# VectorE's order inside a feed-forward chunk: low parts first, the chunk's product second, the other small steps third

### Which function is being tuned?

```python
x = x + 0.5 * _L0_ffn_ref(_layernorm(x))     # f0: 16 experts, 4 of them chosen
x = x + _L0_attn_ref(_layernorm(x))          # at: causal, 16 heads
x = x + 0.5 * _L0_ffn_ref(_layernorm(x))     # f1: as f0
x = x + 0.5 * _L1_ffn_ref(_layernorm(x))     # m0: one expert of 8, with capacity
x = x + _L1_attn_ref(_layernorm(x))          # rg: gated recurrence
x = x + 0.5 * _L1_ffn_ref(_layernorm(x))     # m1: as m0

# _L0_ffn_ref, for tokens xf (n x 128)
scores = sigmoid(xf @ gate_w.T)
sfc = scores + gate_bias
# the two best groups of four by their two best scores; in them the four best experts
topk_w = 2.5 * topk_w / topk_w.sum(-1)
cw = (one_hot(topk_idx, 16) * topk_w[..., None]).sum(1)
hg = einsum('nh,eih->nei', xf, Wg)
hu = einsum('nh,eih->nei', xf, Wu)
y = einsum('nei,ne,ehi->nh', silu(hg) * hu, cw, Wd)
y = y + silu(xf @ Ws_g.T) * (xf @ Ws_u.T) @ Ws_d.T
return x + y

# the router of _L1_ffn_ref, for tokens xt
gates = softmax(xt @ wg)
expert_idx = argmax(gates)
pos = cumsum(one_hot(expert_idx))            # place in the expert's queue
```

### What does the change do?

In both feed-forwards VectorE now makes the steps T, Q and K of a chunk (the low part of a split) first, then the chunk's product, then the rest of its steps. In the second feed-forward the lists `L1_LATER` and that of the next block's router name other chunks. There ScalarE makes the router's exponential behind the chunk's SiLU and no longer ahead of it. That phase has one slot more at its end.

```diff
--- before.py
+++ after.py
@@ -237,7 +237,7 @@
                      (13, "W")]
         L0_LATER = [(-4, "S"), (-3, "A"), (1, "T"), (3, "R"), (4, "r0"), (5, "r1"), (5, "r2"), (6, "r3"), (6, "r4"),
                     (8, "W")]
-        L1_LATER = [(-4, "S"), (-3, "A"), (2, "T"), (4, "R"), (5, "r0"), (5, "r1"), (6, "r2"), (6, "r3"), (7, "r4"),
+        L1_LATER = [(-4, "S"), (-3, "A"), (3, "T"), (5, "R"), (5, "r0"), (6, "r1"), (6, "r2"), (7, "r3"), (7, "r4"),
                     (8, "W")]
         L1_FRONT = [(0, "S"), (2, "A"), (3, "T"), (4, "R1"), (5, "m1"), (6, "C"), (7, "m2"), (7, "m3")]
         front("pre", 0, ST_F0, 0, [(0, "S"), (2, "A"), (3, "T"), (5, "R"),
@@ -285,7 +285,7 @@
             front("f1", NK * (b - 1), ST_F1, b, L1_LATER if b > 1 else
                   [(0, "S"), (1, "A"), (2, "T"), (4, "R"), (5, "r0"), (6, "r1"), (6, "r2"), (7, "r3"), (7, "r4"), (9, "W")])
         for b in range(B - 1):
-            front("f1", NK * b + 12, ST_M0, b, [(0, "S"), (1, "A"), (3, "T"), (4, "R1"), (5, "m1"), (6, "C"), (6, "m2"), (7, "m3")])
+            front("f1", NK * b + 12, ST_M0, b, [(0, "S"), (1, "A"), (3, "T"), (5, "R1"), (6, "m1"), (7, "C"), (7, "m2"), (8, "m3")])
             for j in range(TB):
                 put(*(("f1", NK * b + 21 + j) if b < B - 2 else ("m0", 1)), "D", ST_M0, TB * b + j)
         front("m0", 0, ST_M0, B - 1, L1_FRONT)
@@ -305,7 +305,7 @@
         def beside(key, i):
             return side.get((key, i), ())
 
-        KEYS = [("pre", 11), ("f0", NF + 2), ("at", len(STEPS)), ("f1", NF + 2), ("m0", 8), ("rg", len(RG_ORDER)),
+        KEYS = [("pre", 11), ("f0", NF + 2), ("at", len(STEPS)), ("f1", NF + 3), ("m0", 8), ("rg", len(RG_ORDER)),
                 ("m1", 0)]
 
         nmisc, plan_pe, slots, norms = [], [], [], []
@@ -651,6 +651,12 @@
                 sc.activation(pt[k][:, :, P * (t - k):P * (t - k) + P], src, ACT.Exp,
                               scale=DH ** -0.5).then_inc(exp_done, 1)
 
+            def choice_exp(st, n):
+                bl = router_tiles(st, n)
+                w = bl.stop - bl.start
+                sc.wait_ge(lg_sub, router_step(st, n) + 1)
+                sc.activation(ex[:, 0:w, :], lg[:, 0:w, :], ACT.Exp).then_inc(lg_exp, 1)
+
             def besides(key, i):
                 for name, st, n in beside(key, i):
                     op = (name, st, n)
@@ -685,11 +691,8 @@
                     if name == "FT":
                         sc.wait_ge(misc, at[op] + 1)
                         sc.copy(oh_[:, :], MB).then_inc(o_hi, 1)
-                    if name == "m1":
-                        bl = router_tiles(st, n)
-                        w = bl.stop - bl.start
-                        sc.wait_ge(lg_sub, router_step(st, n) + 1)
-                        sc.activation(ex[:, 0:w, :], lg[:, 0:w, :], ACT.Exp).then_inc(lg_exp, 1)
+                    if name == "m1" and key != "f1":
+                        choice_exp(st, n)
                     if name == "G":
                         sc.wait_ge(rg_mm, n + 1)
                         for k, dst in ((0, rr), (1, ii)):
@@ -751,6 +754,9 @@
                     if key in ("f0", "f1"):
                         if i < NF:
                             silu(int(key[1]), i)
+                        for name, st, n in beside(key, i):
+                            if name == "m1":
+                                choice_exp(st, n)
                     if key == "at":
                         if 0 <= i - P_LAG < NU:
                             exp_unit(i - P_LAG)
@@ -912,9 +918,11 @@
                                     tile_max[g % 2][:, :, :, :].rearrange("p t k h -> p h t k"), X, ALU.max,
                                     negate=True).then_inc(mx_done, 1)
 
-            def besides(key, i):
+            def besides(key, i, urgent=None):
                 for name, st, n in beside(key, i):
                     op = (name, st, n)
+                    if urgent is not None and urgent != (name in ("T", "Q", "K")):
+                        continue
                     if name == "S":
                         if st == ST_F0 and n == 1:
                             v.wait_ge(in_xr, 16)
@@ -1125,7 +1133,13 @@
                 for i in range(count):
                     if key == "at" and i < NU:
                         max_unit(i)
-                    besides(key, i)
+                    if key in ("f0", "f1"):
+                        besides(key, i, True)
+                        if i < NF and (key == "f1" or i >= 4):
+                            mul(int(key[1]), i)
+                        besides(key, i, False)
+                    else:
+                        besides(key, i)
                     if key == "f0" and i == NK:
                         half_in(ST_F0, 0)
                         v.wait_ge(krow_zero, 2)
@@ -1140,8 +1154,6 @@
                         c = slice(1024 * n, 1024 * n + 1024)
                         split_lo(w1l[:, c], stage[:, c], w1h[:, c], 5 + n)
                     if key in ("f0", "f1"):
-                        if i < NF and (key == "f1" or i >= 4):
-                            mul(int(key[1]), i)
                         for n in downs_at(int(key[1]), i):
                             if n % NK == NK - 1:
                                 settle()
```

### Where does the old version spend its time?

The page is one execution under the profiler, slowest core; times in us unless marked ns, Lnnn a source line. Parts: engine busy times, 40 slices in busy tenths (PEclk is TensorE's granted clock), DMA queues, the critical chain, the costliest instruction groups (busy, mean ns, idle before and its releaser), DMA issues. The chain is left out here.

```text
span 616.2 us, 9625 instructions
## 1 busy us (share of the span) xinstructions
PE 522.9 (85%) x3287; PEld 384.8 (62%) x3287; DVE 417.8 (68%) x1239; ACT 259.1 (42%) x451; POOL 218.9 (36%) x239
## 2 busy tenths in 40 slices
PE   4878698998999998899989869789898986768893
PEld 2668596875555654555548758678648934355693
DVE  5697739438786797687636796967548545784581
ACT  4664142314665664566764334532303207320130
POOL 2070624430322232123234352737431631327154
PEclk9889999998999999899999998979999999765997
DMA  6040646623425215132343313213021120111200
GB/s 201 29 134 4 199 136 170 190 77 125 134 79 173 86 63 162 37 97 87 130 161 148 121 36 105 69 54 117 26 66 42 41 85 1 34 41 49 78 28 30
DMA packets 42207, 56.16 MB, mean 91 GB/s; under 512 B 5842, under 2 KB 22768, under 8 KB 41904
## 3 DMA queue, kind: packets, MB, share of 16 engines
q1 hardware_dynamic: 40112, 51.73, 26.8%
q0 software_dynamic: 2048, 3.83, 1.9%
HBM read 40.77 MB, written 15.07 MB: 91 GB/s over the span
## 5 line engine op out<-in xcount | busy, mean ns | idle before, releaser
L906 DVE TENSOR_REDUCE tile_max<-ps 128x4 f32<-128x512 f32 x160 | 101.3, 683 | 27.1 <-PE ps L1274 14.1
L634 ACT ACTIVATE sil<-ps 128x512 f32<-128x512 f32 x72 | 43.0, 598 | 107.8 <-PE ps L1161 107.7
L1159 PE MATMUL ps<-xh,wuh 128*128 128x512 f32 x144 | 65.6, 455 | 15.6 <-DVE pair L893 10.0
L651 ACT ACTIVATE arena_f<-ps 128x512 f32<-128x512 f32 x112 | 61.6, 599 | 30.0 <-PE ps L1290 29.6
L1274 PE MATMUL ps<-arena_r,qrow 128*128 128x512 f32 x160 | 66.7, 429 | 4.2 <-DVE tile_max L906 3.2
L1290 PE MATMUL ps<-arena_r,krow 128*128 128x512 f32 x160 | 69.4, 446 | 1.0 <-issue 0.7
L519 POOL TENSOR_TENSOR xs<-veps,mhalf 128x4 f32<-128x4 f32 x24 | 24.9, 1040 | 121.1 <-DVE veps L797 121.1
L1421 PE MATMUL ps<-maskb,identb 128*128 128x512 bf16 x247 | 61.0, 408 | 6.9 <-ACT mgb L609 5.5
L1161 PE MATMUL ps<-xl,wuh 128*128 128x512 f32 x144 | 59.8, 416 | 0.0
L1160 PE MATMUL ps<-xh,wul 128*128 128x512 f32 x144 | 59.8, 415 | 0.0
L542 POOL TENSOR_SCALAR_AFFINE_SELECT arena_f<-arena_f 128x512 f32<-128x512 f32 x32 | 20.3, 634 | 100.8 <-ACT arena_f L651 100.8
(11 more groups left out here) (203 smaller groups left out, 1185.9 us busy)
## 6 DMA issues: line engine op xcount, KB each, us to landing
xf<-cw_rows SPq DMA_DIRECT2D x44, 256.0 KB, 3.7
cwb_own<-cw_rows SPq DMA_DIRECT2D x20, 256.0 KB, 3.9
arena_f<-in_w SPq DMA_DIRECT2D x2, 2048.0 KB, 10.0
qrow<-q_rows SPq DMA_DIRECT2D x16, 192.0 KB
arena_r<-k_rows SPq DMA_DIRECT2D x64, 48.0 KB
krow<-k_rows SPq DMA_DIRECT2D x16, 192.0 KB
arena_r<-q_rows SPq DMA_DIRECT2D x64, 48.0 KB
disp<-empty SPq DMA_DIRECT2D x2, 1056.0 KB, 8.4
```

Of the source, the lines that this page charges most:

```text
L634: sc.activation(sil[:, n % 2, :], GU[n % 2][:, 0, :], ACT.Silu).then_inc(silu_done, 1)
L651: sc.activation(pt[k][:, :, P * (t - k):P * (t - k) + P], src, ACT.Exp, scale=DH ** -0.5).then_inc(exp_done, 1)
L906: v.tensor_reduce(tile_max[g % 2][:, t, k, :], src, X, ALU.max).then_inc(max_done, 1)
L1159: pe.matmul(dst, ah, bh, start=start, stop=False)
```

### How long did it take before?

| what | value |
| --- | --- |
| time, median of 3 runs | 619.07 us (615.04 to 620.02) |
| the profiled execution: its own time, its span | 617.93 us, 616.2 us |
| TensorE busy | 522.9 us, 85% |
| VectorE busy | 417.8 us, 68% |
| ScalarE busy | 259.1 us, 42% |
| GpSimd busy | 218.9 us, 36% |
| stretch 17 to 160 us: TensorE, VectorE busy; granted clock | 121.27 us, 99.16 us; 0.94 |
| stretch 300 to 440 us: TensorE, VectorE busy; granted clock | 121.07 us, 96.56 us; 0.95 |

### What was predicted before the run?

TensorE was taken to bound both feed-forwards, waiting for VectorE in places. First feed-forward -4, C +5, start +2.5, weights +1 and end -1 gave +3.5 us, so 622.5 us, within 1%; range 611 to 632 us.

### Faster or slower?

Run time went up by 4.4%.

The changed kernel takes 646.43 us against 619.55 us before it: the ratio is 1.0436, interval 1.0392 to 1.0479, so 27 us slower. A ratio is estimated from the fast runs by itself and can differ by some 0.3% from the quotient of the two medians beside it. The profiled execution took 646.12 us with a span of 644.4 us.

What follows compares the result with a forecast made beforehand.

Steps and rivals of the forecast that it cites:

- The bound: Both feed-forwards: TensorE bounds them, but in places waits for VectorE, 10.0 us for products and 9.9 us for the low part.
- The weights step behind the product: Second feed-forward: the wait on the low part becomes one of about the same end on W, net 0 to +2 us per part.
- The choice m1 and its reader C: Second feed-forward: C, in the very next chunk, waits 2.7 us for m1's one-hot rows, twice, +5 us.
- The start of the phase: Second feed-forward's start: OT, FT and the second part's layer norm come behind products, an estimated +2 to +3 us.
- The end of the phase: Second feed-forward's end: the last SiLU no longer waits for the exponential, which may give back 1 us.
- The first feed-forward: First feed-forward: products come earlier, though long layer-norm steps still delay some; -4 us of the 10.0 us of waits.

### Why was the prediction wrong?

**The main cause.** The change took 646.43 us where 619.55 us stood before, and 622.5 us, within 1%, was predicted. In the second feed-forward VectorE's small steps were put behind the chunk's product. The product waits for the SiLU of its own chunk, so each small step came one chunk closer to the matmul or transposition of TensorE that reads it, or right up to it, while the lists left no more room between the step and that reader (the last step of the weights and its transposition kept their chunks, and the choice of one expert moved together with its reader). TensorE works in order and stood still at those readers instead of running the next chunk. With VectorE's old order there and everything else as changed, the kernel took 623.55 us; the order is 22.9 us of the loss, given the new lists. With the order as changed and only the transposition of the routing weights moved one chunk later, it took 630.62 us, and TensorE's waits at it fell from 19.1 us to 3.4 us.

Put back ahead of the product step by step, the kinds of steps give the loss back like this (all as changed otherwise; phase is from the first to the last product of the second feed-forward, in the one execution that was profiled):

| ahead of the product in the second feed-forward | time, us | ratio to before | phase, us | TensorE's waits at W, us |
| --- | --- | --- | --- | --- |
| low parts alone (the change) | 646.43 | 1.0436 | 143.8 | 19.1 |
| also all of chunks 0 and 1 | 639.50 | 1.0300 | 136.7 | 19.1 |
| all layer-norm and attention steps | 636.56 | 1.0286 | 131.7 | 20.1 |
| also r0 to r4 | 629.10 | 1.0153 | 126.0 | 9.7 |
| all steps (old order, new lists) | 623.55 | 1.0063 | 120.1 | 9.7 |
| the kernel before, old lists | 619.55 | 1 | 117.6 | none |

The parts do not simply add up. With r0 to r4 alone ahead of the product the kernel took 643.62 us, 2.8 us less than the whole change, though the waits at W fell from 19.1 to 11.1 us; with the layer norm back as well they brought 7.5 us. The ratios of the second and third row overlap in their intervals.

By place in the phase, from the starts of the products in the two traces:

| products | before, us | after, us | more, us |
| --- | --- | --- | --- |
| 0 to 4 | 11.8 | 19.8 | 8.0 |
| 4 to 12 | 22.5 | 28.3 | 5.8 |
| 12 to 20 | 32.6 | 37.0 | 4.4 |
| 20 to 30 | 35.5 | 42.8 | 7.3 |
| 30 to 35 | 15.2 | 15.9 | 0.7 |

The steps are named as in the lists: S and A are the layer norm, T the transposition, R and R1 the routers' products, r0 to r4 the choice of four experts and its weights, W their transposition, m1 to m3 the choice of one expert and its places, C the running counts that need m1, OT and FT the last steps of attention.

**The bound: right.** It was said that TensorE bounds both feed-forwards and waits for VectorE at places. VectorE's busy time is the same before and after (417.8 and 418.1 us), and TensorE's idle time in the second one rose from 16.8 us of 118.5 to 36.6 us of 144.6. What grew is the waiting at such places.

**The weights step behind the product, net 0 to +2 us for each part: wrong, and the step that failed.** It was foreseen that the wait on the low part would go and one of about the same end at W would come, and the sum took +1 us for all three parts together. That holds for the new lists alone: with VectorE's old order the two waits at R1 of 5.78 and 4.14 us became two at W of 5.59 and 4.16 us. With the new order the waits at W were 3.69, 7.00 and 8.42 us, 19.1 us against the old 9.9 us, and the first of them came where there had been no wait before. Where the waits changed places, the work behind them did too. Before, after the wait at R1 ended, TensorE made R1 while VectorE finished the weights, and one chunk's up products and a down product still stood ahead of W; after the change W stands ahead of R1, and R1 and the up products come behind the end of VectorE's chain, though their own inputs had long been there (the low part that R1 needs was ready at 422.35 us, and R1 began at 429.82 us). Between the products of chunks 20 and 30, with the longest of these waits, the kernel before took 35.5 us and the changed one 42.8 us. Moving W by one chunk in each of the three parts brought 15.8 us (17 us by the ratios), where the sum had +1 us for this term.

**The clock: left out of the sum.** After each of the three waits at W TensorE ran at the lower of its two levels (1.2 and not 2.4 GHz): the 512-column matmuls took 0.63 us and at full clock 0.39 to 0.40 us. Low stretches as such are not new, as the kernel before had them behind its two waits at R1. They came in more places: 12 of the phase's 512-column matmuls took 0.6 us or more before the change, and 28 after it, the new ones at the start of the phase and behind the first wait at W. Over the phase the granted clock fell from 0.94 to 0.88, and TensorE's busy time rose by 6.3 us. With W one chunk later there are 17 such matmuls, and the phase is at 0.95 and 102.77 us busy.

**The choice m1 and its reader C, +5 us: the right size, another split.** 2.7 us twice was predicted, taking 1.94 us for m1 up to its one-hot rows. C waited three times for at most 1.6 us, 4.8 us in all. In the first two parts m1 took 1.08 us up to those rows, as one step of it that had taken 1.04 us now took 0.19 us; in the third, behind the last product, the step took 1.02 us and C still waited only 1.55 us. The transposition behind m3 waited another 1.5 us. Moving m1, m2 and m3 back ahead of the product took 5.6 us off.

**The start of the phase, +2 to +3 us: right in kind, too small.** With chunks 0 and 1 in the old order the kernel took 639.50 us, so the start cost 6.9 us. OT's result came later, and FT waited 1.9 us for it; the layer norm behind the next product let the transposition T wait 3.7 us (1.3 us before), and TensorE then ran its next matmuls at the lower clock (0.63 us for 512 columns).

**The end of the phase, -1 us: wrong.** The last SiLU no longer waits for the exponential, but from product 30 to product 35 the phase took 15.9 us, and 15.2 us before: nothing came back.

**The first feed-forward, -4 us: right in sign, too large.** The new order there alone gives 618.31 us against 620.70 us, ratio 0.9949; so 2 to 3 us came back. Single traces can't place this gain: where their code is the same up to there, the last product of this phase scatters from 126.54 to 131.27 us.

**The new lists.** The prediction did not price them apart from the order. Under the old order they and ScalarE's exponential cost 5.2 us (623.55 against 618.31 us), with 9.7 us of waits for the weights. The new order with the old lists was not run, so the two are told apart only in this direction.

**The range** of 611 to 632 us let the terms be a little off each. It had no room for several that grow together: a later start, three waits at W in place of two at R1, and the lower clock in more places.

### What carries over to other kernels?

Where engines work in order and their steps are placed by hand in numbered chunks, a step that is moved behind the chunk's main operation is one chunk later for its readers; move the readers too, or count for every reader how many chunks lie between. Price such a wait by what the waiting engine had been doing in that time before the change, and add the low clock behind it where the clock was not low before. A removed wait is no credit if the chain that ended it goes on to another reader.

### What did the runs show of the hardware?

VectorE's small steps have no fixed price here. In the changed kernel one step of r0 on 16 elements per partition took 2.00 us and its neighbour 0.16 us (timeline of VectorE):

```profile
419.17 2.00 DVE L856 TENSOR_TENSOR gt<-gt 128x16 f32<-128x16 f32 x1
421.09 0.16 DVE L857 TENSOR_TENSOR gt<-gt 128x16 f32<-128x16 f32 x1
```

GpSimd in the same stretch:

```profile
418.81 1.01 POOL L550 DMA_INDIRECT disp<-xs,idx_s  x1 [0.17 <-issue]
419.84 1.29 POOL L534 TENSOR_TENSOR xd<-xd,cwb_own 128x512 f32<-128x512 f32 x1
```

The long step starts within one GpSimd instruction and ends with the next one (419.84 + 1.29 = 421.13 us and 419.17 + 2.00 = 421.17 us). The four layer-norm tiles likewise took 1.10 us at 383.35 us, between two GpSimd operations, and 3.90 us at 411.41 us, with GpSimd busy but for gaps under 0.2 us. The Trainium skill, "SBUF — State Buffer", section "Who interferes with whom", says that a VectorE instruction with two inputs in SBUF contends with a GpSimd instruction that reads SBUF. The long step of r0 has two such inputs and agrees with that. The layer-norm tiles have one tensor input, so this sentence does not reach them; for them the rows show the coincidence alone. No run here took GpSimd's work away. Such slow steps are not new with the change: the four tiles took 3.89 us at 390.46 us in the kernel before, and VectorE's busy time over the whole kernel is only 0.3 us more. How much of the 27 us comes from where they fall is open.

That moving one transposition of four small matmuls by one chunk, three times in the kernel, is worth 15.8 us of 646 was not expected either.
